# Channel attention: one head at a time, value product a step later, copies and the turn of the maxima moved

**Profile.** One profiled execution on the slowest core, in us unless ns is written; L12 is line 12 of the kernel. 1 busy time (PEld: TensorE's weight loads), 2 busy tenths in 40 slices (PEclk: granted clock), 3 DMA queues, 4 the chain that ended last, 5 costly groups with the idle time before them and its releaser, 6 DMA issues.

```text
span 1908.6 us, 43495 instructions
## 1 busy us (share of the span) xinstructions
PE 1705.7 (89%) x15835; PEld 1009.0 (53%) x15896; DVE 1493.3 (78%) x2884; ACT 1031.0 (54%) x2056; POOL 720.7 (38%) x965
## 2 busy tenths in 40 slices
PE   5999999889999999979968986777777889999998
PEld 2666665556777777755544541222222356656555
DVE  5776666789989899848977889999999478676654
ACT  3656565455555555534336765888888533323222
POOL 4645321378767677513335453444531000000000
PEclk9999999999999999989988997999999999999999
DMA  9601110000000000000001212333321023222121
GB/s 254 177 24 51 30 41 2 7 18 20 15 12 11 12 5 6 2 9 1 1 1 43 55 38 61 85 94 91 98 71 41 18 82 98 78 71 69 58 83 50
DMA packets 87644, 94.62 MB, mean 50 GB/s; under 512 B 17568, under 2 KB 63264, under 8 KB 87456
## 3 DMA queue, kind: packets, MB, share of 16 engines
q1 hardware_dynamic: 83712, 87.76, 16.1%
q10 hardware_dynamic: 2976, 2.32, 0.5%
q0 software_dynamic: 768, 2.10, 0.4%
HBM read 78.51 MB, written 10.22 MB: 46 GB/s over the span
## 4 chain that ended last, share of the span: by engine, by line
PE 22%; DVE 19%; issue 6%; POOL 3%; DMA 2%; SPq 2%; ACT 2%; DVEq 0%; POOLq 0%; ACTq 0%
PE ps L292 18%; DVE arena L1648 11%; POOL arena L1203 2%; PE ps L1915 1%; SPq L1479 1%; DMA ch_out<-arena 1%; PE ps L1912 1%; DMA ch_inverse<-arena 1%; DMA arena<-ch_inverse 1%; PE ps L1558 1%; DVE arena L2496 1%; DVE arena L2492 0%; DVE arena L1257 0%; DVE arena L2008 0%; POOL arena L2069 0%
## 5 line engine op out<-in xcount | busy, mean ns | idle before, releaser
L292 PE MATMUL ps<-arena 128*128 128x512 f16 (+6 forms) x6403 | 1082.1, 322 | 49.6 <-POOL arena L1203 11.1
L292 PEld LDWEIGHTS ps<-arena 128*128 128x128 f16 (+1 forms) x6464 | 601.0, 99 | 428.4 <-issue 29.2
L1634 ACT ACTIVATE arena<-ps 128x512 f32<-128x512 f32 x512 | 278.6, 598 | 74.4 <-PE ps L1566 52.4
L1648 DVE TENSOR_REDUCE arena<-ps 128x4 f32<-128x1024 f32 x256 | 306.7, 1219 | 12.6 <-PE ps L1558 12.4
L1558 PE MATMUL ps<-arena 31*128 31x256 f16 x1024 | 102.6, 277 | 75.3 <-ACT arena L1634 51.2
L1614 PE MATMUL ps<-arena 128*32 128x256 f32 x2048 | 164.3, 393 | 3.1 <-ACT arena L1643 0.6
L2486 DVE TENSOR_TENSOR arena<-ps,arena 128x512 f32<-128x512 f32 x96 | 66.2, 689 | 125.8 <-ACT arena L2378 109.1
L2378 ACT ACTIVATE arena<-ps 128x512 f32<-128x512 f32 x96 | 57.1, 596 | 177.6 <-PE ps L292 177.3
L1558 PEld LDWEIGHTS ps<-arena 31*128 31x128 f16 x1024 | 34.8, 92 | 190.6 <-DVE arena L1648 150.1
L1107 POOL TENSOR_TENSOR arena<-arena 128x512 f32<-128x512 f32 x96 | 98.7, 1042 | 46.2 <-DVE arena L232 44.8
L676 POOL TENSOR_TENSOR arena<-arena 128x256 f32<-128x256 f32 x64 | 39.4, 616 | 189.0 <-DVE arena L642 189.0
(11 more groups left out here) (205 smaller groups left out, 2963.5 us busy)
## 6 DMA issues: line engine op xcount, KB each, us to landing
arena<-moe_cw SPq DMA_DIRECT2D x64, 192.0 KB, 2.7
arena<-moe_cw SPq DMA_DIRECT2D x64, 128.0 KB, 2.9
arena<-in_L_ffn_gate_up_proj SPq DMA_DIRECT2D x16, 384.0 KB, 3.4
ch_out<-arena SPq DMA_DIRECT2D x32, 128.0 KB
arena<-moe_cw SPq DMA_DIRECT2D x64, 64.0 KB, 2.7
ch_keys<-arena SPq DMA_DIRECT2D x48, 64.0 KB, 2.0
arena<-ch_keys SPq DMA_DIRECT2D x64, 48.0 KB
arena<-arena SPq DMA_DIRECT2D x192, 16.0 KB
```

Source lines behind the costliest of these rows:

```text
L292: last = nc.tensor.matmul(out, a, b, start=start and n == 0, stop=stop and n == len(pairs) - 1, skip_group_check=not group)
L1634: nc.scalar.activation(pT[:, b % 3, g], ps[:, T[n % len(T)], :].rearrange("p (u t) -> p u t", u=KD), ACT.Exp, scale=CH_SCALE).then_inc(s_e ...
L1648: nc.vector.tensor_reduce(m[:, half % 2, 2 * half_pair:2 * half_pair + 2, j, :], ps[:, bank(user):bank(user) + 2, :].rearrange("p g (u s) ...
```

**Old kernel.**

- median of 3 runs: 1909.74 us
- profiled execution, its own time: 1910.39 us
- its span: 1908.6 us
- busy: TensorE / VectorE / ScalarE / GpSimd: 1705.7 / 1493.3 / 1031.0 / 720.7 us
- maxima (L1648): 256 reductions: 306.7 us, mean 1219 ns
- exponentials (L1634): 512: 278.6 us, mean 598 ns
- value products (L1614): 2048 matmul records: 164.3 us, mean 393 ns
- 1326 to 1450 us: VectorE / ScalarE / TensorE busy of 124.00 us: 119.45 / 104.90 / 95.99 us
- granted TensorE clock in that stretch: 1.00

**Task.**

```python
def _L1_xattn_ref(qkv, y):
    N_HEADS = 16
    bs, width, length = qkv.shape            # x and ctx_2048, both (32, 64, 256)
    ch = width // N_HEADS                    # 4
    q = qkv.reshape(bs * N_HEADS, ch, length)
    k = v = y.reshape(bs * N_HEADS, ch, -1)
    scale = 1.0 / math.sqrt(math.sqrt(ch))
    weight = jnp.einsum('bct,bcs->bts', q * scale, k * scale)
    weight = jax.nn.softmax(weight.astype(jnp.float32), axis=-1).astype(weight.dtype)
    a = jnp.einsum('bts,bcs->bct', weight, v)
    return a.reshape(bs, -1, length)
...
    x = x + _L1_xattn_ref(_layernorm(x, axis=-1), ctx_2048)
    x = x + _L1_ffn_ref(_layernorm(x, axis=-1), ...)
```

**Modification.** The transposed scores go head by head: the first head of a pair is interleaved with the scores as before, the second has its own wait for a free bank and its two matmuls follow behind; ScalarE waits for each head. The value product lags 17 steps in place of 16. The copy of the outputs stands behind the fourth head of a slot in place of the second. The transposition of the maxima stands behind the value product in its step. VectorE's inversion of the sums and its measuring of finished tiles (mean and variance) move behind the negation of the turned maxima: the inversion of tile - 2 from the second step of slot 5 of a tile to slot 4, the measuring from tile - 3 in slot 3 to tile - 4 in slot 0.

```diff
-CH_B_LAG, CH_C_LAG = 13, 16
+CH_B_LAG, CH_C_LAG = 13, 17
...
-    def scores_turned(t, pair, u):
+    def scores_turned(t, g, u):
         tile, set8 = t // CH_SETS, t % CH_SETS
-        for g in (2 * pair, 2 * pair + 1):
-            rows = slice(32 * g, 32 * (g + 1))
-            last = nc.tensor.matmul(ps[:, T[(t * CH_RGS + g) % len(T)], ...
-        return last
+        rows = slice(32 * g, 32 * (g + 1))
+        return nc.tensor.matmul(ps[:, T[(t * CH_RGS + g) % len(T)], ...
...
+        def bank_free(g):
+            done = b * CH_RGS + g + 1 - len(T)
+            if done > 0:
+                pe.wait_ge(s_exped, done)
...
-            done = b * CH_RGS + 2 * b_pair + 2 - len(T)
-            if done > 0:
-                pe.wait_ge(s_exped, done)
+            bank_free(2 * b_pair)
         for u in range(KD):
             if t < CH_SLOTS:
                 last = scores(t, pair, u)
                 if u == KD - 1:
                     last.then_inc(s_scored, 1)
             if 0 <= b < CH_SLOTS:
-                last = scores_turned(b, b_pair, u)
+                last = scores_turned(b, 2 * b_pair, u)
                 if u == KD - 1:
                     last.then_inc(s_scoredT, 1)
-        if pair == 0 and t % CH_HALF == 0 and 0 < t <= CH_SLOTS:
-            ... (the transposition of the maxima: now behind the value product)
+        if 0 <= b < CH_SLOTS:
+            bank_free(2 * b_pair + 1)
+            for u in range(KD):
+                last = scores_turned(b, 2 * b_pair + 1, u)
+            last.then_inc(s_scoredT, 1)
...
-                    act.wait_ge(s_scoredT, 2 * b + g // 2 + 1)
+                    act.wait_ge(s_scoredT, CH_RGS * b + g + 1)
...
-                if g == 1 and (b - 1) % CH_HALF == 0 and 0 <= half < CH_HALVES:
+                if g == CH_RGS - 1 and (b - 1) % CH_HALF == 0 and 0 <= half < CH_HALVES:
...
             nc.vector.tensor_scalar(mT[:, half % 2], ..., -1.0, None, ALU.mult).then_inc(s_maxed, 1)
-        if pair == 1 and t % CH_SETS == 5 and tile >= 2:
-            invert(dve, tile - 2)
-        if pair == 1 and t % CH_SETS == 3 and tile >= 3:
-            measured(dve, tile - 3)
+            if t % CH_SETS == CH_HALF and tile >= 2:
+                invert(dve, tile - 2)
+            if t % CH_SETS == 0 and SUBS <= tile < TILES:
+                measured(dve, tile - SUBS)
```

More of the change, by code:

```diff
@@ L1475, in load_q @@
         if tile >= CH_RING:
-            sp.wait_ge(s_scoredT, 2 * CH_SETS * (tile - CH_RING + 1))
+            sp.wait_ge(s_scoredT, CH_RGS * CH_SETS * (tile - CH_RING + 1))
         for n in parts:
@@ L1530, in sync @@
             if CH_KEYS_AHEAD <= n + 2 < TILES:
-                sp.wait_ge(s_scoredT, 2 * CH_SETS * max(0, n + 2 - CH_RING + 1))
+                sp.wait_ge(s_scoredT, CH_RGS * CH_SETS * max(0, n + 2 - CH_RING + 1))
                 sp.wait_ge(k_in[n % 2], 16 * CH_RGS * (n // 2 + 1))
@@ L1560, in scores @@
         return last
-    def scores_turned(t, pair, u):
+    def scores_turned(t, g, u):
         tile, set8 = t // CH_SETS, t % CH_SETS
-        for g in (2 * pair, 2 * pair + 1):
-            rows = slice(32 * g, 32 * (g + 1))
-            last = nc.tensor.matmul(ps[:, T[(t * CH_RGS + g) % len(T)], u * D:(u + 1) * D], kp[rows, tile % CH_RING, set8, u * P:(u + 1) * P],
-                                    qp[rows, tile % CH_RING, set8, :], start=True, stop=True)
-        return last
+        rows = slice(32 * g, 32 * (g + 1))
+        return nc.tensor.matmul(ps[:, T[(t * CH_RGS + g) % len(T)], u * D:(u + 1) * D], kp[rows, tile % CH_RING, set8, u * P:(u + 1) * P],
+                                qp[rows, tile % CH_RING, set8, :], start=True, stop=True)
     def tensor_step(pe, n):
@@ L1618, in tensor_step @@
                 last.then_inc(s_mixed, 1)
+        if pair == 0 and t % CH_HALF == 0 and 0 < t <= CH_SLOTS:
+            half = t // CH_HALF - 1
+            user = a_turn(half)
+            pe.wait_ge(s_maxed, max(user - 1, a_second(t - 1) + 1))
+            nc.tensor.transpose(ps[0:32, bank(user), 0:P], m[:, half % 2].rearrange("p g s u -> p (g s u)"), core.ident).then_inc(s_scored, 1)
     def tensor(pe):
@@ L1694, in vector_rest @@
         else:
-            measured(dve, TILES - 5 + k)
+            for tile in {2: (12, 13), 3: (14,), 4: (15,)}[k]:
+                measured(dve, tile)
         if k == 4:
```

**Estimate beforehand.** VectorE, paced by a ScalarE-TensorE loop, and a second loop through SyncE, transfers and GpSimd bound the kernel. About 2 us at the start, 2 at the end, 1 to 2 between, less 1, gave 4 us: 1905.5 us, range 1893 to 1912.

**Outcome.** New time over old: 0.9974, so close to no change.

The changed kernel took 1904.05 us (median of 20 runs, 1896.79 to 1908.81) against 1909.74 us before (median of 20). The ratio is 0.9974, 95% interval 0.9965 to 0.9982: faster by about a quarter of a per cent. One of the 20 runs before took 2075.18 us, far off the others, and the ratio compares fast runs with fast runs. The profiled execution took 1906.64 us, with a span of 1904.8 us against 1908.6.

The account below looks back on a forecast made before the run.

Parts of the forecast that it names:

- second loop: Middle tiles: SyncE, transfers and GpSimd carry the chain of waits at 20.9 us a tile; the change takes nothing out.
- The bank loop: Between turns, scores wait for an exponential to free a bank, pacing VectorE's reductions 1.215 us apart; one head at a time opens it.
- The gain on VectorE alone: Channel stage: about 1.3 us of a tile's 20.7, some 20 us over 16 tiles, most not expected to arrive.
- TensorE's step: Channel stage: two matmuls in one row group lengthen each step by 0.1 to 0.2 us of about 0.25 us slack.
- The inversion at the turn: Inversion and measuring move into VectorE's 0.30 us idle at a turn; VectorE will wait there for sums, 2 us a tile.
- The landing time: Load of the sums, issued at 1384.50 us in the kernel before: landing takes an estimated 2.5 to 3 us.
- That this wait is absorbed: Middle tiles: the second loop absorbs VectorE's wait for the sums, 2 us in each of 14 tiles, without adding time.
- The sum: Whole kernel: about 2 us in first two tiles, 2 in last two, 1 to 2 between, less 1: 4 us gained.
- The feared slower outcome: Middle tiles: the wait for sums adds to the second loop, less half the gain: about 1920 us; chance of slower 0.14.
- the later value product: End of the channel stage: the value product, now later, costs 1 us.

**Why the prediction was right, and which of its terms were off.**

**Main cause.** The change made VectorE's part of a tile 1.4 us shorter (19.28 us from turn to turn, 20.66 before) and the kernel only 5 to 6 us faster over 16 tiles, because a second loop holds the middle tiles: SyncE's program, the transfers and GpSimd's finish and layout of the values, 20.90 us a tile before and 20.79 us after, which the change left nearly as it was. The runs show it: with four of the twelve query loads of a tile (2.27 us of issue) taken out of that loop, and the inversion asked for three reductions later, the same change took 1893.97 us, 19.66 us a tile, 14 us under the kernel before run beside it (1908.24 us). With the loads alone taken out it took 1898.37 us and 20.0 us a tile, as a third loop then held it (turned maxima, the moved loads, store of the outputs, load of the sums, inversion). With the same loads moved in the kernel before, the time was 1906.61 us and the tiles 20.66 us apart, so there this loop was worth about 2 us.

**The bank loop.** That the reductions of the maxima were paced 1.215 us apart by a loop of ScalarE and TensorE, in which scores wait for an exponential to free a bank, and that one head at a time opens it, held: with both heads of a pair again behind one wait, and the rest as changed, eight reductions took 9.67 us in place of 9.14, and a late tile 20.32 us in place of 19.28. The gain on VectorE alone, forecast at 1.3 us a tile, was 1.38 us where nothing else held it.

**TensorE's step.** The estimate was that the second head's two matmuls, now behind the others, lengthen the step by 0.1 to 0.2 us. It holds for some steps and is too high for most. TensorE's timeline of the changed kernel, a step of each kind:

```profile
1428.18 0.28 PE L1558 MATMUL ps<-arena 31*128 31x256 f16 x2
...
1428.52 0.64 PE L1616 MATMUL ps<-arena 128*32 128x256 f32 x8
...
1464.77 0.28 PE L1558 MATMUL ps<-arena 31*128 31x256 f16 x2
...
1464.90 0.47 PE L1565 MATMUL ps<-arena 32*128 32x256 f16 x3
1465.30 0.64 PE L1616 MATMUL ps<-arena 128*32 128x256 f32 x8
```

In the first step the value product starts 0.34 us behind the first scores, in the second 0.53 us; before, it was 0.33 us (1360.46 and 1360.79 us). Between 1170 and 1476 us, at full clock, about six steps of ten are of the first kind, and the others take 0.40 to 0.56 us. The step of the second kind shown here follows the one before it without a gap, and its second head comes later; that it waits there for its bank is likely but not shown. The term cost the forecast nothing, since the step wasn't the limit: VectorE's reductions waited 3.3 us for TensorE in the whole stage, 12.4 us before.

**The inversion at the turn.** That VectorE would wait for the sums where the inversion now stands, behind the negation of the turned maxima, held: 15.0 us in 8 waits between 1219 and 1405 us. The size, 2 us a tile, was high for most of them: the first took 4.88 us, the other seven 1.4 us on average ((15.0 - 4.9) / 7). The landing time was estimated at 2.5 to 3 us; the load of the sums took 2.23 us in the chain. The Trainium skill, "DMA: Bandwidth & Descriptors", section "Anatomy of one DMA — SWDGE (gpsimd) path", puts a fixed part of about 2 us on every transfer whatever its size, for another kind of queue than SyncE's; on SyncE's queue this trace has 2.23 us for the load of the sums (32 KB), close to it, but 3.95 us for a store of 128 KB.

**That this wait is absorbed.** The sum took it that the second loop absorbs the wait. That held in the main: with the inversion put back three reductions later the time was 1902.99 us, and 12.1 us of waiting stood at the reductions in place of 15.0 us at the inversion; a cost of some 2 us is within what the times can't tell. The feared slower outcome, in which the wait adds to the loop, didn't come. Its 1920 us also doesn't follow from its own terms: 14 waits of 2 us less half of a gain of 20 us are 18 us more, about 1928 us.

**The sum.** The forecast was 4 us: 2 us at the start, 2 us in the last tiles, 1 to 2 us between, less 1 us at the end for the later value product. The negations of the turned maxima at the ends of tiles give 1.3 us gained by 1204 us (0.46 us ahead grew to 1.79), 0.3 us lost in the ten tiles up to 1415 us (1.49), and 3.5 us gained from there to the last turn (4.99). In the middle the first tile that waited for the sums took 3.0 us longer than before (24.81 us, 21.81 before), and the nine behind it made good 2.7 us. The end gave more than forecast because the loop lets go by 1426 us, so that about 2.5 tiles ran at VectorE's own pace, at 1.4 us each. The microsecond lost to the later value product wasn't seen: the last value product ended 6.05 us earlier (1495.24 us against 1501.29), more than the last turn was ahead. So the start was put too high by 0.7 us and the middle by about 1.8, the end too low by 1.5, and the last term had the wrong sign. That the total of 4 us came close to the measured 5 to 6 us is partly luck, as these errors cancel.

Still open is how much of the gain belongs to the value product one step later, the later copies of the outputs and the turn at the end of its step; none of these was undone alone.

**What to carry to other kernels.**

An engine that looks saturated may be paced by two loops that nearly meet, as here at 20.66 and 20.90 us a tile; shortening one then yields the difference and little more. Look for the loop in the program orders: an engine that issues everything in one order, with transfers that wait for each other, has a period of its own, which is read from one instruction's start times over many tiles. A wait in such a loop isn't free room: work moved into it was hidden only until the loop got shorter, and then it was in the next one.

**What the runs showed of the hardware that had not been expected.**

Two of a step's matmuls, moved behind the others into a row group (a quarter of the array's rows) that those don't use, left the value product 0.01 us later in most steps and 0.07 to 0.23 us later in the others.

TensorE's granted clock was lower in the changed kernel's profile in several stretches. Behind the first wait for the sums TensorE ran no matmul for 4.62 us; its next three steps, from 1220.52 us, started 1.57 us apart, two of them with value products of 1.08 us in place of 0.64. The window over it:

```profile
1213.00:1222.00 9.00, 3.56 (x48) 1.02 (x48) 4.12 (x6) 3.25 (x8) 0.38 (x3) 0.78 0.31 77
```

The granted clock was 0.78 there, so partly at the lower of its two levels (1.2 GHz), and 1.00 (2.4 GHz) in the kernel before over the same times. From 1222 to 1326 us it was 0.97 (1.00 before). VectorE's reductions waited only 0.3 us for TensorE between 1219 and 1405 us, so little of this reached the tiles.

It did cost time at one place: the 48 matmuls that begin the next stage took 12.22 us in the changed kernel's profile and 10.53 us in that of before. The windows of the two (the kernel after, then before):

```profile
1497.50:1502.50 5.00, 4.84 (x15) 1.92 (x16) 2.62 (x6) 2.78 (x5) 0.00 (x0) 0.66 0.05 10
```

```profile
1503.00:1508.00 5.00, 4.29 (x20) 1.98 (x21) 3.48 (x8) 3.87 (x7) 0.00 (x0) 1.00 0.04 9
```

The granted clock was 0.66 over that stretch, so partly at the lower level, behind a gap of 1.11 us that the kernel before has as well, at 1.00. That took back 1.7 us of the 6.05 us by which the last value product ended earlier. It isn't the change's doing alone: the same 48 matmuls took 10.53 us in three of the kernels made from the changed one, 12.18 us in the one with both heads of a pair behind one wait, and 12.22 us in the kernel before with its loads moved. What decides it isn't shown.
